# Four x chunks and half a rope table, each loaded as two partition halves from two DMA queues

## The chip, the cores and the metric

The kernel runs on one Trainium2 chip. One program runs on all 8 NeuronCores, each on its own slice of the positions. The metric is device time in microseconds of the slowest core, from a run of the whole program; a time is the median of several runs. Each core has TensorE (PE, matmuls), VectorE (DVE), ScalarE (ACT), GpSimd (POOL) and SyncE (SP). SP and ACT each issue DMA transfers on a queue of their own.

## The reference

The input x has 2 sequences of 1024 positions with 128 features, in fp32. Two gated layers follow one another:

```
xn = layernorm(x)
s  = attention(xn)          # q, k, v = xn Wq', xn Wk', xn Wv'; rope on q and k; softmax; Wo
g  = silu(ffn(xn))          # fp4 block-quantised inputs and weights: gate, up, down
x  = x + s * g
xn = layernorm(x)
s  = fast-weight attention over 2 steps per position (16 heads), then a layer norm
g  = silu(mixture of 4 experts, top 2)
x  = x + s * g
```

What matters here is the beginning: the layer norm of x, the projections of q and k, and rope, which multiplies q and k by a table of cosines and sines.

## The kernel before

A core computes one block of 128 positions of both sequences, but needs all 1024 positions of x as keys and values. The host rolls x and the rope table so that a core's own block is always the first. In SBUF x lies as X[128 positions of a block, 8 blocks, 2 sequences, 128 features]. It is worked on in four chunks of two blocks each: chunk n holds blocks 2n and 2n+1, 256 KB, 2 KB in each partition. The rope table, rope[128 features, cos/sin, 1024 positions], is loaded in two parts of 512 KB: the first 512 positions (rope_in[0]) and the rest (rope_in[1]).

Each engine has an instruction stream written out by hand, and streams meet only at semaphores. A DMA adds 16 to its semaphore when it has landed.

- SP (L231 to L244) issues, in this order: x chunks 0 and 2 (L234), the gate and up weights WGU (L235), the first rope part (L236), WD, WB, W1, rows, biases, W2, WO.
- ScalarE (L317 to L325) first issues x chunks 1 and 3 (L321), the attention weights WA (L322) and the second rope part (L323), then loads its function table (L325). Only then does it compute: normalise(n) (L331) writes the normalised tiles XN, copy_xnT(n) (L336) takes their transposes from PSUM, and a copy of the product WVO stands between them.
- VectorE waits for chunk 0, takes statistics (L504) and moments (L515) of chunks 0 and 1, computes nmr (L525) and two tiles of XN (L528), then the block maxima of its own block (L533). Here it waits for chunk 2 (x_in[2]) and mixes the statistics of chunk 2 with the quantisation of xq. Chunk 3 follows. Later it waits for q_done and rope_in[0] and multiplies q with the table (L592, L589), and k chunk by chunk (L609).
- GpSimd computes rstd by a power for each chunk (L268).
- TensorE runs 22 transposes of the identity with no use for their result (L933), then transposes chunk 0 (L944), waits for WA, multiplies Wv with Wo (L953), projects q (L956), transposes chunks 1 and 2, projects the keys of chunks 0 and 1 (L949), transposes chunk 3, then transposes xq (L968), and goes on with keys 2 and 3 and the scores (L974, L979).

The order on TensorE is fixed, so a wait in it stops all behind it:

```
transpose_xn(0)
pe.wait_ge(wa_in, 16)
mm(YY[:, 896:1024], WA[:, 4, :], WA[:, 5, :], ...)   # wvo
pe.wait_ge(xnT_ready, 1)
...                                                  # q
transpose_xn(1)
transpose_xn(2)
keys(0)
keys(1)
transpose_xn(3)
```

Of the kernel before, what the change touches and what calls it, by code (L numbers as in the profile page):

```python
# [7 lines left out]
P = 128  # L8
SEQS, SEQ, D = 2, 1024, 128
BLOCKS = SEQ // P  # L10
HALF = SEQ // 2
HB = BLOCKS // 2
CHUNKS = 4
# [16 lines left out]
def recurrent_d2_kernel(nc, x, w_attn0, w_gate_up, w_down, rope, w_qkvb, w_o, rows, w1, b1, w2, b2, out):  # L30
# [11 lines left out]
    with ctx:  # L42
        def sb(name, shape, dt=fp32):
            return ctx.enter_context(nc.sbuf_tensor(name, shape, dt))
# [4 lines left out]
        def sem(name):  # L49
            return ctx.enter_context(nc.semaphore(name))  # L50


        X = sb("X", [P, BLOCKS, SEQS, D])
# [5 lines left out]
        ROPE = XN_ROPE[:, 2 * SEQ:4 * SEQ].rearrange("p (m s) -> p m s", m=2)  # L59
# [118 lines left out]
        x_in = [sem(f"x_in{n}") for n in range(CHUNKS)]  # L178
        wgu_in, wd_in, wa_in = sem("wgu_in"), sem("wd_in"), sem("wa_in")
        rope_in = [sem(f"rope_in{h}") for h in range(2)]  # L180
# [43 lines left out]
        def by_seq(ap):  # L224
            return ap.rearrange("p (t k) -> p t k", t=SEQS)
# [2 lines left out]
            return ap.rearrange("p t d -> p (t d)")  # L228


        @block.sync  # L231
        def _(sp):
            for n in (0, 2):
                sp.dma_start(X[:, 2 * n:2 * n + 2, :, :], x[:, 2 * n:2 * n + 2, :, :]).then_inc(x_in[n], 16)  # L234
            sp.dma_start(WGU_ALL[:, :].rearrange("p (n c k) -> p n c k", n=2, c=3), w_gate_up).then_inc(wgu_in, 16)  # L235
            sp.dma_start(ROPE[:, :, 0:HALF], rope[:, :, 0:HALF]).then_inc(rope_in[0], 16)  # L236
            sp.dma_start(WD[:, :], w_down).then_inc(wd_in, 16)
            sp.dma_start(WB[:, :], w_qkvb).then_inc(wb_in, 16)
            sp.dma_start(W1[:, :].rearrange("p (e f) -> p e f", e=EXPERTS), w1.rearrange("e d f -> d e f")).then_inc(w1_in, 16)
            sp.dma_start(ROWS[:, :], rows).then_inc(rows_in, 16)  # L240
            sp.dma_start(B1[:, :], b1).then_inc(b1_in, 16)
            sp.dma_start(B2[:, :], b2).then_inc(b2_in, 16)
            sp.dma_start(W2[:, :, :], w2.rearrange("e (c p) d -> p (e c) d", p=P)).then_inc(w2_in, 16)
            sp.dma_start(WO[:, :, :], w_o).then_inc(wo_in, 16)  # L244
            for t in range(SEQS):
                sp.wait_ge(out_ready, t + 1)
                sp.dma_start(out[:, t, :], OUT[:, t, :]).then_inc(out_sent, 16)
            sp.wait_ge(out_sent, 16 * SEQS)
# [68 lines left out]
        @block.scalar  # L317
        def _(act):
            sc = nc.scalar
            for n in (1, 3):  # L320
                act.dma_start(X[:, 2 * n:2 * n + 2, :, :], x[:, 2 * n:2 * n + 2, :, :]).then_inc(x_in[n], 16)  # L321
            act.dma_start(WA[:, :, :], w_attn0).then_inc(wa_in, 16)  # L322
            act.dma_start(ROPE[:, :, HALF:SEQ], rope[:, :, HALF:SEQ]).then_inc(rope_in[1], 16)  # L323
            act.wait_ge(const_ready, 1)
            sc.activation(table[:, :], minus_half[:, 0:1], ACT.Exp)  # L325
# [159 lines left out]
        def _(dve):  # L485
# [3 lines left out]
            def mark(ins):  # L489
                steps[0] += 1  # L490
                ins.then_inc(dve_step, 1)
                return steps[0]
# [10 lines left out]
            def one_statistic(col):  # L503
                return v.bn_stats(st[:, col, :], X[:, col // 2, col % 2, :])  # L504

            def statistics(n):
                dve.wait_ge(x_in[n], 16)
                for col in range(4 * n, 4 * n + 4):
                    last = one_statistic(col)
                return mark(last)  # L510
# [21 lines left out]
            def block_max(q, src, b):  # L532
                return v.tensor_reduce(q[0][:, b], blocks(src), axis=X_AX, op=ALU.max, apply_absolute_value=True)  # L533
# [11 lines left out]
            def rounded(q, a, e):  # L545
                return v.scalar_tensor_tensor(a, q[4][:, e], 1.5 * STEP, a, ALU.max, ALU.subtract)

            spread(0, moments(0, statistics(0)))
            k = moments(1, statistics(1))
            normalise(0)  # L550
            spread(1, k)
# [5 lines left out]
            wd, bd, ed = WD[:, :], slice(0, FF0 // BLK), slice(0, FF0)  # L557
            dve.wait_ge(xn_dve, 2)
            k = mark(block_max(q_x, own, b))
            dve.wait_ge(x_in[2], 16)  # L560
            one_statistic(8)
            need(k)
            k = mark(block_scale(q_x, b))
# [9 lines left out]
            dve.wait_ge(x_sized, 1)  # L573
            k = mark(rounded(q_x, a, e))
            s3 = moments(3, statistics(3))
            normalise(2)
            spread(3, s3)
# [4 lines left out]


            dve.wait_ge(q_done, 1)
            dve.wait_ge(rope_in[0], 16)
            Q = HH[:, 0:512].rearrange("p (m t k) -> p m t k", m=2, t=SEQS)

            def swapped(m):
# [14 lines left out]
            def chunk(n):  # L603
                return slice(2 * n * P, 2 * n * P + 2 * P)

            def roped(n, table, dst):
                dve.wait_ge(k_done, n + 1)
                dve.wait_ge(rope_in[n // 2], 16)
                return v.tensor_tensor(dst[:, :, chunk(n)], by_seq(K_SLOTS[n]),  # L609
                                       ROPE[:, table, chunk(n)].unsqueeze(1).broadcast_to([P, SEQS, 2 * P]), ALU.mult)  # L610

            def cosine(n):
                roped(n, 0, KC).then_inc(kc_ready, 1)

            def sine(n):
                roped(n, 1, KS).then_inc(ks_ready, 1)
# [606 lines left out]
```

## Time and profile before

| | us |
|---|---|
| median of 3 runs | 81.8 |
| lowest, highest run | 81.66, 82.62 |
| the profiled execution, its own time | 81.48 |
| its span on the slowest core (core 5) | 79.7 |
| its span on the fastest core (core 3) | 76.2 |

The span is the time from the first to the last instruction of a core; the time of an execution is longer by what lies around it. The profile's page shows the slowest core. Engines there: PE is matmuls, PEld their weight loads, POOL is GpSimd, SPq and ACTq the issuing of DMAs by SyncE and ScalarE. The line PEclk gives the clock granted to TensorE in each fortieth of the span, in tenths of its full speed. L504 is line 504 of the kernel. A chain of waits is followed back from a late instruction to what released it, and so on to the start.

### The profile page before, as it was taken

How to read it: one execution, taken by the hardware profiler on the slowest of the kernel's cores; microseconds unless marked ns; L12 is line 12 of the kernel's file. 1: busy time of each engine (PE TensorE's matmuls, PEld its weight loads, DVE VectorE, ACT ScalarE, POOL GpSimd, SP SyncE). 2: the span in 40 equal slices, each digit the busy share in tenths (PEclk: the TensorE clock that was granted, in tenths of full speed). 3: DMA queues.
4: the chain of work that ended last, by engine and by line, in shares of the span. 5: the costliest groups of instructions: out<-in, count | busy, mean ns of one | idle time of the engine just before them, and what ended most of it. 6: DMA issues, size and time to landing. Idle time of an engine off the chain costs nothing.

```text
span 79.7 us, 1074 instructions; the slowest of 8 cores (76.2 to 79.7 us)
## 1 busy us (share of the span) xinstructions
PE 68.4 (86%) x337; PEld 48.7 (61%) x337; DVE 61.4 (77%) x185; ACT 41.5 (52%) x90; POOL 23.4 (29%) x30
## 2 busy tenths in 40 slices
PE   2992099999999999978997999999899999999700
PEld 2990067444644565767993444555699999899600
DVE  0005999975989989998857156999999999997970
ACT  0510179893610626898342699897944464346100
POOL 4000555786008321000020200835999000000230
PEclk9999955555999999999999999999999999999995
DMA  0899999999999400000000000000000000000011
GB/s 14 206 269 306 326 339 327 304 316 313 241 316 278 167 4 0 8 4 0 0 0 0 0 0 0 0 0 0 0 8 0 0 0 0 0 0 4 0 33 33
DMA packets 3485, 7.60 MB, mean 95 GB/s; under 512 B 404, under 2 KB 920, under 8 KB 3352
## 3 DMA queue, kind: packets, MB, share of 16 engines
q1 hardware_dynamic: 2776, 6.10, 25.5%
q10 hardware_dynamic: 704, 1.44, 5.8%
q8 instruction: 2, 0.03, 0.1%
q14 instruction: 3, 0.02, 0.1%
HBM read 7.41 MB, written 0.13 MB: 95 GB/s over the span
## 4 chain that ended last, share of the span: by engine, by line
PE 58%; DVE 21%; DMA 8%; ACT 6%; issue 2%; POOLq 1%; POOL 1%; DVEq 0%; ACTq 0%
PE R L1123 9%; PE R L1062 9%; DMA X<-in_x 8%; PE HH L1113 7%; DVE st L504 4%; PE R L944 3%; PE YY L1062 2%; PE HH L1024 2%; PE R L974 2%; PE R L979 2%; PE R L949 2%; PE HH L1062 2%; PE YY L949 2%; PE HH L949 2%; DVE mv L515 2%
## 5 line engine op out<-in xcount | busy, mean ns | idle before, releaser
L301 POOL TENSOR_TENSOR PRT<-KCS 128x1024 f32<-128x1024 f32 x4 | 9.4, 2368 | 7.8 <-DVE KCS L756 7.8
L1123 PEld LDWEIGHTS R<-W,hT 128*128 128x128 f32 x64 | 8.9, 191 | 0.9 <-ACT hT L471 0.4
L1123 PE MATMUL R<-W,hT 128*128 128x128 f32 x64 | 9.3, 276 | 0.0
L504 DVE BATCH_NORM_STATS2 st<-X 128x6 f32<-128x128 f32 x16 | 3.7, 277 | 6.8 <-DMA X<-in_x 6.8
L331 ACT ACTIVATE XN_ROPE<-X,nmr,rstd 128x128 f32<-128x128 f32 x14 | 5.9, 482 | 5.9 <-DVE nmr L525 5.9
L471 ACT ACTIVATE hT<-HH,B 128x256 f32<-128x256 f32 x14 | 6.2, 477 | 4.4 <-PE HH L1113 2.5
L1113 PE MATMUL HH<-x1T,W 128*128 128x256 f32 x28 | 8.2, 385 | 0.3 <-ACT hT L471 0.3
L1062 PE MATMUL R<-WB,x1T 128*128 128x512 f32 x16 | 7.5, 597 | 0.5 <-ACT x1T L412 0.5
L944 PE MATMUL R<-ident,XN_ROPE 128*128 128x128 f32 x16 | 4.5, 409 | 3.7 <-DVE XN_ROPE L528 3.6
L268 POOL TENSOR_TENSOR rstd<-ve,minus_half 128x4 f32<-128x4 f32 x4 | 4.3, 1066 | 9.6 <-DVE ve L520 9.6
L944 PEld LDWEIGHTS R<-ident,XN_ROPE 128*128 128x128 f32 x16 | 2.9, 197 | 6.6 <-DVE XN_ROPE L528 3.9
L933 PE MATMUL YY<-ident 128*128 128x128 f32 x22 | 4.9, 416 | 1.5 <-POOL ident L258 1.5
L756 DVE SCALAR_TENSOR_TENSOR KCS<-R,XN_ROPE 128x1024 f32<-128x1024 f32 x3 | 3.7, 1225 | 3.0 <-ACT XN_ROPE L444 3.0
L933 PEld LDWEIGHTS YY<-ident 128*128 128x128 f32 x22 | 4.6, 224 | 1.5 <-POOL ident L258 1.5
L310 POOL TENSOR_TENSOR rstd<-ve,minus_half 128x1 f32<-128x1 f32 x2 | 1.2, 587 | 14.4 <-DVE ve L886 14.4
L1113 PEld LDWEIGHTS HH<-x1T,W 128*128 128x128 f32 x28 | 4.4, 190 | 1.4 <-ACT hT L471 0.7
L1062 PEld LDWEIGHTS R<-WB,x1T 128*128 128x128 f32 x16 | 2.9, 190 | 3.8 <-issue 3.8
L296 POOL TENSOR_TENSOR rstd<-ve,minus_half 128x1 f32<-128x1 f32 x2 | 1.1, 561 | 13.0 <-DVE ve L732 13.0
L760 DVE TENSOR_REDUCE fs<-KCS 128x16 f32<-128x1024 f32 x4 | 4.8, 1212 | 0.0
L764 DVE TENSOR_REDUCE dots<-PRT 128x16 f32<-128x1024 f32 x4 | 4.7, 1196 | 0.0
L444 ACT ACTIVATE XN_ROPE<-XN_ROPE 128x1024 f32<-128x1024 f32 x4 | 4.2, 1054 | 0.1
L440 ACT ACTIVATE XN_ROPE<-R 128x1024 f32<-128x1024 f32 x3 | 3.1, 1019 | 2.1 <-PE R L1062 2.1
(224 smaller groups left out, 159.3 us busy)
## 6 DMA issues: line engine op xcount, KB each, us to landing
WB<-in_w_qkvb SPq DMA_DIRECT2D x1, 1546.0 KB, 15.5
W<-in_w SPq DMA_DIRECT2D x1, 1024.0 KB, 18.2
X<-in_x SPq DMA_DIRECT2D x2, 256.0 KB, 6.5
X<-in_x ACTq DMA_DIRECT2D x2, 256.0 KB, 6.7
XN_ROPE<-in_rope SPq DMA_DIRECT2D x1, 512.0 KB, 11.6
XN_ROPE<-in_rope ACTq DMA_DIRECT2D x1, 512.0 KB, 12.0
WO<-in_w_o SPq DMA_DIRECT2D x1, 512.0 KB, 18.3
WGU<-in_w_gate_up SPq DMA_DIRECT2D x1, 384.0 KB, 8.6
```

What stands on the lines that cost most here:

```text
L301: gp.tensor_tensor(PD[:, n, :], F[:, f0, :], F[:, f1, :], ALU.mult).then_inc(prod_ready, 1)
L331: sc.activation(XN[:, i, t, :], X[:, i, t, :], ACT.Identity, bias=nmr[:, col:col + 1], scale=rstd[:, col:col + 1]).then_inc(xn_act, 1)
L471: sc.activation(hT[:, f % 8, :], H[f], ACT.Gelu, bias=B1[:, f:f + 1]).then_inc(hT_ready, 1)
L504: return v.bn_stats(st[:, col, :], X[:, col // 2, col % 2, :])
L760: return mark(v.tensor_reduce(fs[:, n, :], by_head(F[:, n, :]), axis=X_AX, op=ALU.add))
L764: return mark(v.tensor_reduce(dots[:, n, :], by_head(PD[:, n, :]), axis=X_AX, op=ALU.add))
L933: tr(YY[:, 512:512 + P], ident[:, :], ident[:, :])
L944: last = tr(XT_SLOTS[n][:, (2 * t + i) * P:(2 * t + i + 1) * P], XN[:, 2 * n + i, t, :], ident[:, :])
L949: mm(K_SLOTS[n], WA[:, 2, :], XNT[:, :, 2 * n:2 * n + 2, :], start=True, stop=True).then_inc(k_done, 1)
L1062: return mm(R[:, m * 512:m * 512 + 512], x1T[:, t, :], WB[:, col + m * 512:col + m * 512 + 512], start=True, stop=True)
L1113: mm(H[f], W1[:, f * P:(f + 1) * P], x1T[:, :, :].rearrange("p t k -> p (t k)"), start=True, stop=True).then_inc(mlp1_done, 1)
L1123: last = mm(y, hT[:, f % 8, t * P:(t + 1) * P], W2[:, f, :], start=f == ex * FT, stop=f == (ex + 1) * FT - 1)
```

## The change

Each of the four x chunks is now loaded by two DMAs: partitions 0 to 63 by SP, partitions 64 to 127 by ScalarE, both counting on the chunk's own semaphore, which is therefore waited for at 32. All eight come first on their queues, in the order of the chunks. The first half of the rope table is divided in the same way; ScalarE issues its part behind WA and ahead of the second half of the table, which stays whole. Nothing else moves: the computing instructions of all engines are the same and in the same order.

```diff
+        LOW, HIGH = slice(0, P // 2), slice(P // 2, P)
+
+        def load_x(queue, n, rows):
+            queue.dma_start(X[rows, 2 * n:2 * n + 2, :, :], x[rows, 2 * n:2 * n + 2, :, :]).then_inc(x_in[n], 16)
+
+        def load_rope(queue, rows):
+            queue.dma_start(ROPE[rows, :, 0:HALF], rope[rows, :, 0:HALF]).then_inc(rope_in[0], 16)
+
         @block.sync
         def _(sp):
-            for n in (0, 2):
-                sp.dma_start(X[:, 2 * n:2 * n + 2, :, :], x[:, 2 * n:2 * n + 2, :, :]).then_inc(x_in[n], 16)
+            for n in range(CHUNKS):
+                load_x(sp, n, LOW)
             sp.dma_start(WGU_ALL[:, :].rearrange("p (n c k) -> p n c k", n=2, c=3), w_gate_up).then_inc(wgu_in, 16)
-            sp.dma_start(ROPE[:, :, 0:HALF], rope[:, :, 0:HALF]).then_inc(rope_in[0], 16)
+            load_rope(sp, LOW)
...
         @block.scalar
         def _(act):
             sc = nc.scalar
-            for n in (1, 3):
-                act.dma_start(X[:, 2 * n:2 * n + 2, :, :], x[:, 2 * n:2 * n + 2, :, :]).then_inc(x_in[n], 16)
+            for n in range(CHUNKS):
+                load_x(act, n, HIGH)
             act.dma_start(WA[:, :, :], w_attn0).then_inc(wa_in, 16)
+            load_rope(act, HIGH)
             act.dma_start(ROPE[:, :, HALF:SEQ], rope[:, :, HALF:SEQ]).then_inc(rope_in[1], 16)
...
-                dve.wait_ge(x_in[n], 16)
+                dve.wait_ge(x_in[n], 32)
...
-            dve.wait_ge(x_in[2], 16)
+            dve.wait_ge(x_in[2], 32)
...
-            dve.wait_ge(rope_in[0], 16)
+            dve.wait_ge(rope_in[0], 32)
...
-                dve.wait_ge(rope_in[n // 2], 16)
+                dve.wait_ge(rope_in[n // 2], (32, 16)[n // 2])
```

ScalarE's program from its start, before the change. Each row is an instruction, its line, what it writes and reads, the shape, and how often it stands in a row:

```order
L321 DMA X<-in_x 128x512 x2
L322 DMA WA<-in_w_attn 128x768
L323 DMA XN_ROPE<-in_rope 128x2x512
L325 ACT_TABLE_LOAD
L325 ACTIVATE table<-minus_half 128x1
L331 ACTIVATE XN_ROPE<-X,nmr,rstd 128x128 x2
```

The same place after the change:

```order
L234 DMA X<-in_x 64x512 x4
L330 DMA WA<-in_w_attn 128x768
L237 DMA XN_ROPE<-in_rope 64x2x512
L332 DMA XN_ROPE<-in_rope 128x2x512
L334 ACT_TABLE_LOAD
L334 ACTIVATE table<-minus_half 128x1
L340 ACTIVATE XN_ROPE<-X,nmr,rstd 128x128 x2
```

Two whole chunks became four halves, half a rope table came in behind WA, and the table load has three more issues ahead of it.

SyncE's program from its start, before the change:

```order
L234 DMA X<-in_x 128x512 x2
L235 DMA WGU<-in_w_gate_up 128x768
L236 DMA XN_ROPE<-in_rope 128x2x512
L237 DMA WD<-in_w_down 128x352
L238 DMA WB<-in_w_qkvb 128x3092
```

And after it:

```order
L234 DMA X<-in_x 64x512 x4
L243 DMA WGU<-in_w_gate_up 128x768
L237 DMA XN_ROPE<-in_rope 64x2x512
L245 DMA WD<-in_w_down 128x352
L246 DMA WB<-in_w_qkvb 128x3092
```

The bytes of x on this queue are the same as before, those of rope are half.

## Rows read from the trace of the kernel before

**Rows 1.** The page, part 2: busy tenths and granted clock in 40 slices, core 5.
```profile
PE   2992099999999999978997999999899999999700
...
PEclk9999955555999999999999999999999999999995
```

**Rows 2.** Spans of cores: first to last instruction, mean granted TensorE clock.
```profile
core 1: 78.1 us, clock 0.950
core 2: 78.8 us, clock 0.919
core 3: 76.2 us, clock 0.998
...
core 5: 79.7 us, clock 0.924
```

**Rows 3.** Chain of waits of core 5, 0 to 24 us: start us, us, what.
```profile
0.74 6.09 DMA X<-in_x
...
14.21 0.06 DVE nmr L525
...
18.17 1.71 PE YY L949 x2
...
20.36 0.22 PE YY L968 x2
20.57 0.86 PE R L949 x2
```

**Rows 4.** Chain of waits of core 2, 0 to 24 us.
```profile
1.66 10.38 DMA WA<-in_w_attn
...
16.29 1.71 PE HH L949 x2
...
19.48 0.22 PE YY L968 x2
```

**Rows 5.** Chain of waits of core 1, 0 to 24 us.
```profile
1.65 10.71 DMA WA<-in_w_attn
...
18.80 0.22 PE YY L968 x2
```

**Rows 6.** Stretches, four of core 5, four of core 1: last columns PEclk, DMA share, GB/s.
```profile
2.00:4.00 2.00, 2.00 (x11) 2.00 (x11) 0.00 (x0) 1.13 (x1) 0.00 (x0) 1.00 0.85 205
2.00:8.00 6.00, 4.40 (x21) 4.08 (x20) 1.12 (x8) 1.49 (x2) 0.00 (x0) 1.00 0.96 260
7.00:8.00 1.00, 0.00 (x0) 0.00 (x0) 0.97 (x8) 0.00 (x0) 0.00 (x0) 1.00 1.00 251
12.00:18.00 6.00, 5.89 (x15) 3.39 (x16) 5.23 (x25) 5.38 (x15) 4.41 (x5) 0.50 0.99 316
...
0.00:4.00 4.00, 2.48 (x12) 2.48 (x13) 0.00 (x0) 1.17 (x1) 0.95 (x11) 1.00 0.60 140
4.00:6.00 2.00, 2.00 (x12) 1.83 (x10) 1.51 (x10) 0.32 (x2) 0.01 (x1) 1.00 0.60 60
12.00:16.00 4.00, 3.60 (x14) 3.13 (x15) 2.96 (x14) 2.01 (x6) 2.20 (x4) 0.53 1.02 288
16.00:18.00 2.00, 2.00 (x9) 0.95 (x7) 1.70 (x5) 2.00 (x6) 1.88 (x2) 1.00 0.99 318
```

**Rows 7.** Timeline of core 1, 0 to 10 us: start us, us, engine, line, operation.
```profile
0.74 0.88 ACTq L321 DMA_DIRECT2D X<-in_x  x2
...
2.83 1.28 ACT L325 ACT_TABLE_LOAD   x1 [2.83 <-issue]
...
4.42 0.87 DVE L504 BATCH_NORM_STATS2 st<-X 128x6 f32<-128x128 f32 x4 [4.42 <-DMA X<-in_x]
...
7.25 0.88 ACT L331 ACTIVATE XN_ROPE<-X,nmr,rstd 128x128 f32<-128x128 f32 x2 [2.92 <-DVE nmr L525]
```

**Rows 8.** The page, part 6: DMA issues of core 5, KB each, us to landing.
```profile
WA<-in_w_attn ACTq DMA_DIRECT2D x1, 384.0 KB, 9.5
```

**Rows 9.** The rope table on core 1: what the engines that use it waited for.
```profile
  DMA XN_ROPE<-in_rope: 1.0, 1
```

## The prediction

> **What bounds the kernel now.** I read the page first, then the spans of all cores, then the chain of waits of each core, and last the stretches around the first microseconds. The page [rows 1] shows a TensorE that is busy nearly all the time, but also a granted clock that falls to half in the sixth to tenth of 40 slices, just when the kernel gets going. The spans [rows 2] differ by 3.5 us between cores that run one program on equal shapes: 76.2 us on core 3, 79.7 us on core 5. The measured time is that of the slowest core, so the question is what makes a core slow.
>
> The chains answer it. I take as a milestone the start of the transposes of xq on TensorE (L968), the last step before the score matmuls. On core 5 it starts at 20.36 us [rows 3], on core 2 at 19.48 [rows 4], on core 1 at 18.80 [rows 5]. Span less milestone is 59.3 us on all three (79.7 - 20.4, 78.8 - 19.5, 78.1 - 18.8). Behind the milestone the cores run alike; all that distinguishes them lies ahead of it, and so does all that this change touches.
>
> Ahead of it there are two kinds of chain. On core 5 (0 and 4 are like it) the chain begins with chunk 0 of x: issued at 0.74, landed at 6.83, then VectorE's statistics and moments of three chunks to nmr of chunk 2 at 14.21, then ScalarE and TensorE [rows 3]. On cores 1 and 2 (3, 6 and 7 are like them) it begins with the attention weights WA, landed at 12.36 and at 12.04 [rows 4, 5]: the product of Wv and Wo stands in TensorE's order ahead of the queries and of the transposes of chunks 1 and 2, so nothing of those starts before WA. From WA's landing to the milestone it takes 6.44 us on core 1 and 7.44 on core 2.
>
> The 1.0 us between these two is TensorE's speed. Core 2 spends 1.71 us on two key matmuls (L949), core 5 as well, where the row of L949 behind the milestone takes 0.86 for two [rows 3, 4]. The granted clock is 0.50 on core 5 from 12 to 18 us, the lower level of 1.2 GHz; core 1 has 0.53 from 12 to 16 us and 1.00 (2.4 GHz) from 16 to 18 [rows 6]. What the engine did before: it had run out of warm-up transposes and idled, on core 5 with no matmul at all from 7 to 8 us [rows 6], and on core 1 until WA landed.
>
> **The change, part by part.** (a) Chunk 0. Now it is the first 256 KB on SP's queue, beside chunk 1 on ScalarE's queue, and both share what flows. After, its halves are first on both queues, and chunk 1 comes behind both, so chunk 0 needs about half of the bytes that it needs now. On core 5 205 GB/s flow from 2 to 4 us [rows 6]: 262 KB are there at about 3.3 us. What lies between last byte and waiting engine I set at 0.3 to 0.4 us, an estimate from core 1: there 4 us at 140 GB/s are 0.56 MB by 4 us, a little more than the 0.52 MB of chunks 0 and 1, and VectorE starts chunk 0 at 4.42 [rows 6, 7]. So chunk 0 lands at about 3.6 instead of 6.83 on core 5, and some 0.8 us earlier on core 1. The bounds: not earlier than 3.0, not later than now.
>
> Why 6.83 on one core and 4.4 on another, with one program? The flow falters: on core 1 it is 140 GB/s over the first four microseconds and 60 over the next two [rows 6]. Chunk 0 had just landed there; on core 5 its last packets had not. A chunk 0 that asks for half the bytes is through before this on nearly all cores. That is where the gain lies: three cores lose their late start.
>
> (b) What is late next. With chunk 0 at 3.6, core 5's chain of 13.5 us from chunk 0 to milestone would reach it at 17.1, but WA takes over: it landed there at 1.65 + 9.5 = 11.15 [rows 8], which with 6.44 to 7.44 us gives 17.6 to 18.6. So core 5 leaves the last place, and cores 1 and 2 are the slowest: WA at 12.36 and 12.04 as today.
>
> (c) WA itself. Ahead of it on ScalarE's queue stood two chunks of 256 KB, now four halves of 128 KB: the same 512 KB, and the same on SP's queue. It is issued later: an issue of x takes 0.44 us (0.88 for two) [rows 7], so with two more WA's goes out at about 2.5 instead of 1.65. This costs nothing as long as the queue still holds bytes of x then, and it does: x is 1 MB, and about half of it had flowed by 4 us [rows 6]. What I can't see in the trace of before is at what rate transfers to half of the partitions run. Bounds from rows: at best as now (0, or 0.3 us gained should both queues fill more evenly); at worst the 205 GB/s of core 5's start for all of x, instead of the 260 that it averages from 2 to 8 us [rows 6]. 1.05 MB at 205 is 5.1 us, at 260 it is 4.0: 1.1 us for WA. I take 0.2, nearer to nothing, since both halves of the partitions are asked for at once.
>
> The Trainium skill speaks against this part. "SBUF — State Buffer", section "Door 1: The DMA port swizzle", says that partitions 0 to 63 reach only 8 of the 16 ports and gives 196 GB/s for such a transfer against 328 for 128 partitions, with 6% more for two at once; "DMA: Bandwidth & Descriptors", section "Rules for kernel authors", advises one transfer of 128 partitions over two of disjoint halves. By these figures x would take an estimated 5.0 us in place of 3.2, and WA would be 1.8 us late; with that the milestone would be at 21.3 and the time near 82.4, inside the third rival below. The rows so far only bear out that two queues share what there is.
>
> (d) ScalarE's other issues. It issues three transfers more ahead of its table load: two of x, 2 x 0.44 us, and half a rope, up to 0.7 (the issues of WA and rope fill the 1.18 us from 1.65 to 2.83). The load moves from 2.83 to about 4.4 and ends, with its 1.28 us, at 5.7 [rows 7]. It is first wanted for chunk 0's normalisation, 2.8 us behind the start of its statistics (4.42 to 7.25, rows 7), now at about 6.4. Hidden by 0.7 us; if that cover goes it costs the excess, on cores that then wait for WA anyway: nothing.
>
> (e) The waits. x_in[n] and rope_in[0] now ask for 32. Behind the wait for chunk 2 VectorE holds the scale of xq and nmr of chunk 1. Chunk 2 is now behind three quarters of x instead of all, so earlier by up to 0.5 us; chunk 3 is as before. Half of the rope table's first part moves to ScalarE's queue, where only WA is ahead of it: 256 KB fewer stand ahead of its end on SP, roughly 1 us. Core 1's VectorE waited 1.0 us for it [rows 9], which goes; it was hidden behind TensorE's 6.44 us there, so I count nothing. The second part gets 256 KB more ahead of it, a microsecond, and is wanted only by the cosine of chunk 2, behind the milestone: nothing.
>
> **The sum.** Slowest milestone: 20.36 (core 5) becomes 19.48 + 0.2 = 19.7 (core 2). Span 19.7 + 59.3 = 79.0. The profiled execution took 81.48 us with a span of 79.7, so 1.8 us lie around it: 80.8. The median of the runs, 81.8, stands 0.3 above the profiled one; carried from there the gain of 0.7 gives 81.1. I say 80.9, about 1% faster; this measurement tells about 2% from no change.
>
> **Rivals.** First, **faster than that**: TensorE's clock. If the low stretch starts and ends earlier on all cores, with the transposes of chunk 0, all go by core 1's 6.44: 12.36 + 6.44 + 59.3 + 1.8 = 79.9, and with WA as early as on core 5 on all, 78.7. For it: core 1 shows that case. Against: the gap that TensorE idles until WA gets longer, not shorter, from about 7.5 to 12 us. Chance 0.25.
>
> Second, **no change**: the late chunk 0 isn't a matter of its bytes but of single slow packets among them, which a halved chunk has too; or the change moves only who waits first, and a core with WA at 12.36 and a long low stretch gets to where core 5 is now (12.36 + 7.44 is 19.8, and two more key matmuls at 1.71 instead of 0.86 make 20.7). Time 81.5 to 82.0. Chance 0.20.
>
> Third, **slower**: the half-partition transfers flow so slowly that WA comes late. It decides from 0.9 us on (20.36 - 19.48): beyond that the time is above today's. With the bound of 1.1 us from (c), and as much again for the 0.5 MB of rope and the chunks behind one another, WA lands 2.2 us later: 19.48 + 2.2 + 59.3 + 1.8 = 82.8; with TensorE at the low level through both key matmuls and the transposes, 83.8. For it: every transfer is half as long and carries its own semaphore. Against: the runs are as long as before, 2 KB of a partition each. Chance 0.15.
>
> My own case, 80.2 to 81.4, has 0.40.
>
> **Chances and range.** Faster by over 2% is below 80.2: nearly all of the first rival, 0.24. Slower by over 2% is above 83.4: two thirds of the third rival, 0.10. The rest is 0.66. The range from 79.3 to 83.0 leaves out about 0.07 of the first rival and 0.11 of the third.
>
> **What would show it.** Right: VectorE's first statistics at 3.3 to 4.0 us on all eight cores; chains of all cores that begin with WA, at 10 to 12.6 us; spans closer together; the slowest milestone near 19.7 and 59.3 us behind it; the wait for the rope table gone. Wrong: WA beyond 13 us, or GB/s near 200 from 2 to 8 us (step c); chunk 0 still near 7 us on some core (step a); a low stretch that reaches past 19 us on a core with a late WA (second rival).

## The result and the profile after

The change makes the kernel slower: 83.03 us median of 20 runs (82.09 to 84.12). The kernel before, run beside it on the same chip, had a median of 82.52 us. Both medians also hold runs disturbed by a lower clock on one die; the ratio, which leaves those out, is 1.018 (95% interval 1.014 to 1.021). At 81.8 us that is 1.5 us more. The changed kernel was run three more times beside later experiments, and was slower each time: 1.026, 1.013 and 1.021.

The profiled execution took 82.85 us with a span of 81.1 on its slowest core. Spans and mean granted clocks of some cores after the change:

```profile
core 1: 79.1 us, clock 0.953
...
core 6: 78.3 us, clock 0.951
core 7: 81.1 us, clock 0.933
```

The fastest and the slowest core of before [rows 2] were 3.5 us apart, these are 2.8 apart, but all have moved up. The chain of waits of core 7, 0 to 26 us (start us, us, what), answers to [rows 3 to 5]:

```profile
0.74 0.58 ACTq L234
...
1.35 0.74 ACTq L234
...
3.40 11.71 DMA WA<-in_w_attn
...
15.15 0.80 PE YY L962 x2
15.95 1.71 PE HH L965 x4
17.66 1.57 PE R L953 x8
...
21.76 0.22 PE YY L977 x2
```

The milestone (transposes of xq, L968 before, L977 now) starts at 21.76 us instead of 20.36. What lies behind it is unchanged: 81.1 - 21.76 is 59.3 us, on core 1 79.1 - 19.86 is 59.2. The whole loss lies ahead of the milestone, and there in one piece: WA is issued at 3.40 us instead of 1.65 and lands at 15.1, where the latest landing before was 12.36 [rows 5]. On all eight cores the chain now begins with WA, whose latest landing on a core (15.1) is 2.75 us later than the latest before.

What happened in the first microseconds, from the timeline of core 7 (start us, us, engine, line, operation, idle time before and its releaser), beside [rows 7]:

```profile
0.74 2.43 SPq L234 DMA_DIRECT2D X<-in_x  x4
0.74 2.62 ACTq L234 DMA_DIRECT2D X<-in_x  x4
...
3.40 0.59 ACTq L330 DMA_DIRECT2D WA<-in_w_attn  x1
...
4.63 1.99 ACTq L332 DMA_DIRECT2D XN_ROPE<-in_rope  x1
4.94 0.87 DVE L513 BATCH_NORM_STATS2 st<-X 128x6 f32<-128x128 f32 x4 [4.94 <-DMA X<-in_x]
...
6.65 1.28 ACT L334 ACT_TABLE_LOAD   x1 [6.65 <-issue]
...
8.05 0.87 ACT L340 ACTIVATE XN_ROPE<-X,nmr,rstd 128x128 f32<-128x128 f32 x2
```

Four halves take 2.62 us to issue, 0.65 us each, where a whole chunk took 0.44: a half costs more of the engine's time than a whole. It isn't the shape of the half alone, as the issue of WA, itself unchanged, takes 0.59 us behind the halves and took 0.45 behind whole chunks. This row is core 1 before:

```profile
1.65 0.45 ACTq L322 DMA_DIRECT2D WA<-in_w_attn  x1
```

Chunk 0 is there at 4.94 us; on the eight cores its statistics start between 4.48 and 5.02. That is sooner on core 5 (6.85 before, 4.95 now), but later on cores 1, 3 and 6. Core 1, which started at 4.42 [rows 7], is now at 5.02:

```profile
5.02 0.87 DVE L513 BATCH_NORM_STATS2 st<-X 128x6 f32<-128x128 f32 x4 [5.02 <-DMA X<-in_x]
```

The page's part 6 (issues, KB each, us to landing) and the page's line of GB/s in 40 slices:

```profile
GB/s 0 206 112 192 258 245 266 249 404 372 276 331 321 230 182 18 8 4 0 0 0 0 0 0 0 0 0 0 0 8 0 0 0 0 0 0 4 0 32 32
...
XN_ROPE<-in_rope ACTq DMA_DIRECT2D x1, 512.0 KB, 19.0
...
WA<-in_w_attn ACTq DMA_DIRECT2D x1, 384.0 KB, 11.7
```

WA takes 11.7 us from issue to landing on this core, where it took 9.5 on core 5 before [rows 8] and 10.7 on core 1 [rows 5], though it starts 1.75 us later. The second half of the rope table takes 19.0.

### The profile page after: what moved, and what is told of

Read it like the earlier page. It is cut to its first block, busy times and chain, and to the rows that moved or that the text cites. A ratio compares the mean times of both kernels' runs of the same rounds, so it can differ in the third digit from the quotient of the medians.

```text
span 81.1 us, 1079 instructions; the slowest of 8 cores (78.3 to 81.1 us)
## 1 busy us (share of the span) xinstructions
PE 65.7 (81%) x337; PEld 47.7 (59%) x337; DVE 61.4 (76%) x185; ACT 41.6 (51%) x90; POOL 23.4 (29%) x30
## 4 chain that ended last, share of the span: by engine, by line
PE 56%; DMA 14%; DVE 11%; ACT 8%; ACTq 3%; issue 2%; POOLq 1%; POOL 1%; DVEq 0%
DMA WA<-in_w_attn 14%; PE R L1132 9%; PE R L1071 9%; PE HH L1122 7%; ACTq L234 3%; PE R L953 2%; PE YY L1071 2%; PE HH L1033 2%; PE R L983 2%; PE R L988 2%; PE R L958 2%; PE HH L1071 2%; PE HH L965 2%; ACT XN_ROPE L340 2%; DVE sg L552 2%
## 5 line engine op out<-in xcount | busy, mean ns | idle before, releaser
L942 PE MATMUL YY<-ident 128*128 128x128 f32 x22 | 4.4, 391 | 1.5 <-POOL ident L266 1.5
L962 PE MATMUL YY<-WA 128*128 128x128 f32 x2 | 0.8, 502 | 5.7 <-DMA WA<-in_w_attn 5.7
## 6 DMA issues: line engine op xcount, KB each, us to landing
WA<-in_w_attn ACTq DMA_DIRECT2D x1, 384.0 KB, 11.7
```

The source lines that it names most:

```text
L942: tr(YY[:, 512:512 + P], ident[:, :], ident[:, :])
```

## The experiments

A single profiled execution says little of a landing: chunk 0, loaded by the same instructions, landed at 5.7 us in the profile of before (mean over the cores), and in experiments that leave x alone at 7.7 (e1) and 6.8 (e10). So I go by the ratio of the runs first and use as landing the mean over all eight cores, from each core's own rows (issue plus time to landing). Kernels of one set ran on one chip, each beside the kernel before. A landing comes from one profiled execution for each kernel, on different chips, and the kernel before has only one such profile; three profiles of one kernel (e2) gave 11.8, 12.2 and 12.7 us for WA. Differences of less than about 1 us between single landings therefore show little.

**First set: which part is it?** One theory was that the halves of x delay WA, by their issue or by what flows; its rival that the divided rope table costs, by the transfer more on ScalarE's queue. e1 changes the kernel before, the others the changed kernel.

```diff
e1_rope_only (kernel before, x left whole):
-            sp.dma_start(ROPE[:, :, 0:HALF], rope[:, :, 0:HALF]).then_inc(rope_in[0], 16)
+            sp.dma_start(ROPE[0:P // 2, :, 0:HALF], rope[0:P // 2, :, 0:HALF]).then_inc(rope_in[0], 16)
...
+            act.dma_start(ROPE[P // 2:P, :, 0:HALF], rope[P // 2:P, :, 0:HALF]).then_inc(rope_in[0], 16)
e2_x_only (changed kernel, rope whole again):
-            load_rope(sp, LOW)
+            sp.dma_start(ROPE[:, :, 0:HALF], rope[:, :, 0:HALF]).then_inc(rope_in[0], 16)
...
-            load_rope(act, HIGH)
e3_by_block (changed kernel, a chunk divided into its two blocks of 128 columns, all 128 partitions each; rope as changed):
-            queue.dma_start(X[rows, 2 * n:2 * n + 2, :, :], x[rows, 2 * n:2 * n + 2, :, :]).then_inc(x_in[n], 16)
+            i = 2 * n + (rows is HIGH)
+            queue.dma_start(X[:, i, :, :], x[:, i, :, :]).then_inc(x_in[n], 16)
e4_even_odd (changed kernel; x and rope):
-        LOW, HIGH = slice(0, P // 2), slice(P // 2, P)
+        LOW, HIGH = slice(0, P, 2), slice(1, P, 2)
```

> The kernel before with only the rope table's first half divided over both queues; x is loaded in four whole chunks as before. Theory A (the halves of x cost the time: ScalarE issues four of them before WA, each taking about 0.6 us, and they flow slower, so WA lands about 1.8 us later): WA is issued at 1.65 and lands as before, at 9.8 to 12.4 us over the cores, and the time is that of before, ratio 0.995 to 1.005. Theory B (the rope half, which takes bandwidth beside WA and WGU, is what makes WA late): ratio 1.01 to 1.02.

> The changed kernel with the rope table's first half put back whole on SyncE's queue; the eight halves of x stay. Theory A (the halves of x cost the time): WA is issued near 3.4 us and lands at 12.4 to 15 us, ratio to before 1.012 to 1.022, as the whole change. Theory B (the rope half costs the time): ratio 0.99 to 1.00.

> The changed kernel, but a chunk of x is divided by its two blocks instead of by partitions: SyncE loads block 2n, ScalarE block 2n+1, each for all 128 partitions with 1 KB per partition. The number of transfers and their bytes are those of the changed kernel. Theory C (it is the 64 partitions: such a transfer is slower to issue, 0.6 us instead of 0.44, and flows slower): issues of x take 0.44 us or less, WA is issued by 2.6 us and lands 1 us or more earlier than after the change, ratio to before 0.99 to 1.005. Theory D (it is the number of transfers, each with its own cost whichever partitions it has): issues take 0.6 us, WA lands as late as after the change, ratio 1.012 to 1.025.

> The changed kernel, but the halves are the even and the odd partitions, for x and for the rope part, instead of the lower and the upper 64: 64 partitions in each transfer, 2 KB in each, spread over the whole range. Theory C1 (a transfer to the lower 64 partitions is slow because it reaches only a part of what writes into SBUF): x flows faster, the last chunk lands before 9 us, and WA lands 1 us or more earlier than after the change, ratio 1.00 to 1.01. Theory C2 or D (64 rows per transfer or the number of transfers is what costs): as the changed kernel, ratio 1.012 to 1.022.

Measured: e1 1.005 (1.000 to 1.010), e2 1.015 (1.006 to 1.024), e3 1.004 (0.996 to 1.011), e4 1.004 (0.997 to 1.011). The divided rope alone costs at most 1%. e4 keeps every issue of the change (WA goes out at 3.4 to 3.55 us, the halves of x take 2.43 to 2.77 us for four) and still stands near the kernel before, so neither the time of issue nor the 64 rows of a transfer is enough for the loss. At this point e2 looked as if lower and upper halves of x carried it. That reading fell later.

**Second set: is it WA's place, or the side?** Beside the changed kernel again (after_again), e5 issues WA behind two halves on ScalarE's queue instead of four, e7 does so with x divided by blocks and rope whole, and e8 lets both queues fetch from the same side at the same time.

```diff
e5_wa_third, e7_block_wa_third:
             for n in range(CHUNKS):
                 load_x(act, n, HIGH)
-            act.dma_start(WA[:, :, :], w_attn0).then_inc(wa_in, 16)
+                if n == 1:
+                    act.dma_start(WA[:, :, :], w_attn0).then_inc(wa_in, 16)
e8_same_side (SP; ScalarE the same with chunks 2 and 3):
-            for n in range(CHUNKS):
-                load_x(sp, n, LOW)
+            for side in (LOW, HIGH):
+                for n in (0, 1):
+                    load_x(sp, n, side)
```

> The changed kernel again, beside the next three on one chip. Its ratio to before should be 1.014 to 1.021 as measured, with WA landed at 12.4 to 15 us and every core's chain beginning with it. If it is 1.00 to 1.01 here, the ratios of the even-and-odd and by-block kernels (1.0035 each) would be a matter of the chip and not of how the chunks are divided.

> The changed kernel with WA issued on ScalarE's queue behind the halves of chunks 0 and 1 and ahead of those of chunks 2 and 3. Theory A (WA's landing is what sets the time of the changed kernel): WA lands 1.5 to 2.5 us earlier, near 11 us, chunk 3 up to 1.5 us later; the ratio to before falls to 0.99 to 1.00. Theory E (VectorE's chain from chunks 2 and 3, or TensorE's low clock, takes over at once): WA lands earlier and the ratio stays at 1.01 to 1.02.

> Chunks divided by block over both queues (128 partitions each), WA behind chunks 0 and 1, and the rope table's first half whole on SyncE's queue as before. Theory A with C (WA's landing sets the time, and transfers over all 128 partitions issue in 0.46 us and flow better): chunk 0 near 4.5 us, WA near 10.5, ratio to before 0.975 to 0.99, the best so far. Theory E (the late chunks or the clock take over): 0.995 to 1.005.

> The same eight halves of x as in the changed kernel in another order: SyncE loads the lower halves of chunks 0 and 1, then their upper halves; ScalarE the lower halves of chunks 2 and 3, then the upper. So both queues write the lower 64 partitions first, and then both the upper, instead of one side each. Chunk 0 is whole only behind three transfers. Theory C1 (a transfer to one side of the partitions is limited by that side): the flow from 2 to 6 us falls well below the 187 GB/s that the changed kernel has on average from 2 to 8, to 100 to 140, the last of x lands after 11.5 us, WA after 14.5, ratio 1.03 or more. Theory F (sides don't matter): the last of x and WA land as after the change, 10.0 and 13.5 us on average; only chunk 0 is late, by 2 to 3 us, ratio 1.015 to 1.03.

Measured: after_again 1.026 (1.018 to 1.033), e5 1.032 (1.022 to 1.040), e7 1.020 (1.011 to 1.029), e8 1.020 (1.008 to 1.033). Moving WA ahead does bring it sooner, in e5 to 9.8 us (mean) instead of 13.2, and makes the kernel no faster. The chain of core 0 in e5, 0 to 26 us, shows why:

```profile
2.87 10.33 DMA X<-in_x
...
15.30 0.33 DVE xq L556
...
22.54 0.22 PE YY L978 x2
```

All eight chains begin with a late chunk of x there; chunk 3 is landed at 12.8 us (mean) instead of 9.8. The bytes ahead of the milestone are the same, and here the order only picked who is last. In e7, too, all eight chains begin with a chunk of x. e8 doesn't hold chunk 0 fixed (it lands at 7.9 us, since it shares its queue with chunk 1's halves and the other queue works for chunks 2 and 3), so its ratio alone can't tell what the side costs. The flow can: with both queues on one side, 187 GB/s from 2 to 8 us (mean over the cores), where the four profiles of the changed kernel have 163 to 187. The fall to 100 to 140 that a limit by the side would give did not come. Whether fetching opposite sides at once costs anything is not settled by e8.

**Third set: twice the same, and dividing WA.** e4_again and after_third repeat on one chip. e10 is the kernel before with WA divided by columns between both queues; e11 has x divided by blocks, rope whole, and WA divided.

```diff
e10_wa_divided (SP, behind its x; ScalarE's part in place of WA whole; PE waits for 32):
+            sp.dma_start(WA[:, 3:6, :], w_attn0[:, 3:6, :]).then_inc(wa_in, 16)
             sp.dma_start(WGU_ALL[:, :].rearrange("p (n c k) -> p n c k", n=2, c=3), w_gate_up).then_inc(wgu_in, 16)
...
-            act.dma_start(WA[:, :, :], w_attn0).then_inc(wa_in, 16)
+            act.dma_start(WA[:, 0:3, :], w_attn0[:, 0:3, :]).then_inc(wa_in, 16)
```

> Even and odd partitions once more, now beside the changed kernel on one chip. If it is the side (lower or upper partitions on one queue) that costs, 0.3% over the kernel before as in the first run, and 1.2 to 2% under the changed kernel of the same chip. If the first run's difference was the chip's, both stand alike at about 1.8%.

> The changed kernel, as the run to compare with: 1.5 to 2.6% over the kernel before by either theory.

> The kernel before, with the attention weights divided between both queues by columns (all 128 partitions each, 192 KB each, right behind x and ahead of the gate weights). Theory: the milestone waits for the last byte of x and WA together, so 192 KB less of the gate weights ahead of them is worth 0.5 to 0.7 us of WA's landing at some 300 GB/s; the cores that start with chunk 0 do not gain, so 0 to 0.7 us, ratio 0.992 to 1.0. Rival: the weights are there sooner but the slowest core waits for chunk 0 (7.25 us before): 1.00. If the further transfer costs as the halves of x did: above 1.005.

> x divided by 128-column blocks with all partitions, rope whole, and WA divided by columns behind it. Theory: chunk 0 lands at 4.2 to 5.8 us on all cores as in the run by blocks, and WA some 0.6 us sooner than the 12.2 there; the last place goes from chunk 0 as well as from WA, so 0.5 to 1.2 us faster than the kernel before, ratio 0.985 to 0.995. Rival: what flows from 2 to 8 us falls as soon as x is divided in any way (187 against 212 GB/s), and the gain only pays for it: 1.00 to 1.005.

Measured: e4_again 1.002 (0.998 to 1.006) and after_third 1.013 (1.007 to 1.019) on one chip: even and odd partitions instead of lower and upper ones are worth 1.1%, at the same issues, for x and rope together. e10 0.996 (0.991 to 1.000), e11 0.993 (0.988 to 0.999). In e10 WA lands at 10.4 us instead of 11.2, and chains of seven cores begin with chunk 0; so in the kernel before WA and chunk 0 were close rivals for the last place, and taking one away is worth less than half a per cent. In e11 both are taken away (chunk 0 at 5.0, WA at 10.7), and it is the fastest here, by 0.7%. The interval of e10 reaches 1.000, so its gain is not clear of noise.

**Fourth set: the division of x alone, and WA's lateness taken away.** e2_again, e13 and e14 have rope whole and differ in how x is divided. e12 is the changed kernel with WA divided as in e10.

```diff
e13_block_x_only: e2_x_only with
+            queue.dma_start(X[:, 2 * n + (rows is HIGH), :, :], x[:, 2 * n + (rows is HIGH), :, :]).then_inc(x_in[n], 16)
e14_even_odd_x_only: e2_x_only with
+        LOW, HIGH = slice(0, P, 2), slice(1, P, 2)
e12_after_wa_divided: the changed kernel with
+            sp.dma_start(WA[:, 3:6, :], w_attn0[:, 3:6, :]).then_inc(wa_in, 16)
+            act.dma_start(WA[:, 0:3, :], w_attn0[:, 0:3, :]).then_inc(wa_in, 16)
```

> Only x divided into lower and upper partitions, rope whole, as the run to compare the next two with. If the halves of x carry the cost by themselves: 1.0 to 1.8% over the kernel before. If the first run's 1.5% (interval 0.6 to 2.4%) was mostly chance and the cost needs the divided rope too: 0 to 0.8%.

> x divided by blocks of 128 columns, all 128 partitions in each, rope whole. If it is the lower and upper partitions that cost: 0 to 0.5% over the kernel before, and at least 0.8% under the lower/upper x of the same chip. If dividing x costs in any way: alike, 1.0 to 1.5%.

> x divided into even and odd partitions, rope whole: 64 rows, and as late an issue of WA (3.4 us) as lower and upper halves. If the side costs: 0 to 0.5% over the kernel before. If 64 rows or the late issue cost: 1.0 to 1.8%, as the lower/upper x of the same chip.

> The changed kernel, with WA divided by columns between both queues right behind x. If the changed kernel loses its time because WA lands late, this takes the loss away: WA some 1 us earlier than 13.4 (mean over the cores), 1.0 to 1.3% under the changed kernel, so 1.000 to 1.008 of the kernel before. If the halves cost by late chunks 2 and 3 as much (x whole at 10 instead of 8.6 us), the chains then begin with x and it stays at 1.012 to 1.020.

Measured: e2_again 1.000 (0.995 to 1.005), e13 1.001 (0.997 to 1.005), e14 1.005 (1.001 to 1.010), e12 0.996 (0.991 to 1.000). The side theory for x falls: with rope whole, lower and upper halves of x cost nothing here. And e12 keeps all that the change did, divided x and divided rope, and the loss is gone. The slowest chain of it, core 4, 0 to 23 us:

```profile
3.56 9.25 DMA WA<-in_w_attn
...
12.85 0.80 PE YY L963 x2
...
20.39 0.22 PE YY L978 x2
```

WA is there at 12.8 us, on the slowest core of the changed kernel at 15.1. The changed kernel itself did not run on this chip; on three others it lost 1.3 to 2.6%. So the late landing of WA is what costs.

**Fifth set: x alone beside the whole change.** It asks whether the 1.5% of e2 was the chip's.

> The changed kernel once more, beside the next one on one chip: 1.3 to 2.6% over the kernel before, if its loss does not hang on the chip.

> Only x divided into lower and upper partitions, rope whole, for the third time (1.5%, then 0.0%). If the divided rope, whose upper half goes ahead on the queue of WA's side and shares what flows while WA is on its way, is the part that costs: 0 to 0.8% over the kernel before and at least 0.8% under the changed kernel. If the difference between the two earlier runs was the chip's: as the changed kernel, 1.3% or more.

Measured: after_fourth 1.021 (1.016 to 1.027), e2_third 0.996 (0.990 to 1.001), on one chip. Made whole again, the rope table takes the loss away entirely. The slowest cores of both, after_fourth's core 6 first (chain of waits, 0 to 23 us), then e2_third's core 2:

```profile
3.56 11.45 DMA WA<-in_w_attn
...
21.82 0.22 PE YY L977 x2
```

```profile
3.29 10.03 DMA WA<-in_w_attn
...
20.52 0.22 PE YY L976 x2
```

**The sum of it.** WA's landing in us, mean over eight cores, from one profile of each run, and in brackets the ratio to the kernel before. The first column gives in brackets when WA was issued. e5, e7, e8, e10 and e11 are left out, as they also move or divide WA or change the order of x:

| x \ rope's first half | whole | lower/upper | even/odd |
|---|---|---|---|
| whole (WA issued at 1.65) | 11.2 (1) | 12.4 (1.005) | |
| by blocks (2.62) | 11.5 (1.001) | 12.2 (1.004) | |
| even/odd (3.4) | 12.2 (1.005) | | 12.3, 12.4 (1.004, 1.002) |
| lower/upper (3.4) | 12.7, 12.2, 11.8 (1.015, 1.000, 0.996) | 13.5, 13.2, 13.6, 13.4 (1.018, 1.026, 1.013, 1.021) | |
| the same, WA divided | | 11.5 (0.996) | |

Two delays of WA of about 1 us each add up. One comes with x in 64-partition halves, whichever: 12.2 on the mean instead of 11.2, with 11.5 for blocks. It rests on the single profile of the kernel before, so its size is rough. The other comes with rope in lower and upper halves: 0.6 to 1.2 us more in the second column than in the first (on the one chip that had both, 13.4 against 11.8); in even and odd halves 0.1 to 0.2. Up to some 12.4 us on the mean the time hardly responds. My reading, not tested by itself, is that chunk 0, which is at 4.6 to 5.5 us instead of 5.7 to 7.7, gives back as much on the cores that start with it (and where x is whole, those cores hold the last place). Only both delays together pass that: 13.4 us, 2% slower. It shows more plainly on the core where WA is latest, since the slowest core sets the time: 15.0 to 15.2 us in all four profiles of the changed kernel, 12.4 to 13.8 in all others of the table with WA whole.

What goes with the divided rope shows in what flows from 8 to 14 us. Core 3 of before, of the changed kernel, of e2_again, of e3_by_block and of e4_again, one after the other (stretch, busy us of PE, PEld, DVE, ACT and POOL, PEclk, DMA share, GB/s):

```profile
8.00:14.00 6.00, 4.55 (x17) 3.66 (x17) 5.90 (x31) 4.85 (x13) 3.87 (x5) 1.00 0.98 318
```

```profile
8.00:14.00 6.00, 2.15 (x8) 1.56 (x9) 5.59 (x29) 3.54 (x10) 3.55 (x4) 0.62 1.04 272
```

```profile
8.00:14.00 6.00, 2.02 (x7) 1.52 (x8) 5.35 (x31) 3.34 (x9) 2.03 (x2) 0.64 1.04 352
```

```profile
8.00:14.00 6.00, 3.11 (x11) 2.45 (x11) 4.87 (x26) 4.34 (x11) 3.52 (x4) 0.63 0.99 269
```

```profile
8.00:14.00 6.00, 2.19 (x7) 1.51 (x7) 4.34 (x27) 3.58 (x10) 2.39 (x3) 0.53 1.03 310
```

Averaged over the cores: 327 GB/s before, 324 to 344 in the five kernels with rope whole whose order is otherwise that of the change (e2 three times, e13, e14); 278 to 291 in all nine with rope in lower and upper halves (the changed kernel four times, e1, e3, e5, e8, e12); 320 and 312 with even and odd ones. The DMA engines are as busy throughout (share 1.01 to 1.06) and move an eighth less. Of this stretch, some 4.2 to 5.4 us lie ahead of WA's landing. At 325 instead of 282 GB/s they carry 0.18 to 0.23 MB more, an estimated 0.6 to 0.8 us at the lower rate: most of the delay in the table. That the lower flow is what delays WA is argued from this agreement; no run changed the flow alone. In e12, where the flow is as low (282), WA divided lands early enough all the same.

## Why the prediction was wrong

It said 1% faster, 80.9 us, range 79.3 to 83.0; it is 1.8% slower. The third rival happened, with a chance of 0.15: WA comes late, the last place doesn't leave WA, and its price of 82.8 us was near. It had 1.1 us for x and as much again for rope; about 1.0 and up to 1.2 came. Two thirds of its chance were put above 83.4 us, though its own price lay under that.

- **The frame** held. The milestone with 59.3 us behind it carried all the difference, in every kernel here whose chain passes it: 79.6 - 20.39 is 59.2 in e12.
- **Step (a)**, chunk 0: right for the cores that were late, short in size, and wrong for core 1. It landed at 4.8 us on the mean, within 0.6 us on all cores, not at 3.6; on core 1, where 0.8 us were to be gained, it came 0.6 us later. The flow was as assumed (206 GB/s from 2 to 4 us on core 5, so 0.41 MB by 4 us), but VectorE had chunk 0, 0.26 MB, only at 4.95. What had flowed by then may in part have been chunk 1's; no view shows which. The faltering flow doesn't explain the late chunk 0 of core 5 before either: at 260 GB/s from 2 to 8 us [rows 6] about 1.3 MB had flowed by 7 us, more than all of x, and chunk 0 landed at 6.83.
- **Step (b)**: right as to who is last. No chain begins with chunk 0 any more; WA takes over.
- **Step (c)**, the one that failed: WA was to land 0.2 us later, at most 1.1. It landed 2.2 us later on the mean (13.4 of four profiles against 11.2) and 2.75 on the slowest core. Three terms of it were wrong. A half was priced at a chunk's 0.44 us of issue and takes 0.65, so WA went out at 3.40 instead of 2.5. "This costs nothing as long as the queue still holds bytes of x" is not borne out: the landing is later where the issue is later, 11.2, 11.5 and 12.2 us at 1.65, 2.62 and 3.4. That it is the issue and not the flow of halves was not separated: from 2 to 8 us 212 GB/s flow before, 197 in e13, 158 to 186 in e2 and e14. And the divided rope was left out of this step's sum for WA, though its halves flow while WA does: about 1 us, the larger surprise.
- **The bound of (c)**: 1.1 us was taken from one core's two rates, 205 and 260 GB/s. What x cost came near it (1.0), by luck: on the mean over the cores 212 GB/s flowed before and 187 after, both below the rates of core 5. For rope this step had no bound; only the third rival priced it.
- **The sentence of the skill in (c)**. Its estimate, WA 1.8 us late and a time near 82.4, came nearer than mine. The Trainium skill ("SBUF — State Buffer", section "Door 1: The DMA port swizzle") names the lower 64 partitions as reaching half of the ports; the 6% for two at once stands on the same page, in the section "Can I just issue two DMAs to hit both halves?". For rope the traces agree in direction: lower and upper halves move 278 to 291 GB/s, even and odd ones 312 to 320. For x they don't: e2 costs nothing in two of three runs, e14 lands WA as late as e2, and e8, with both queues on one side, keeps a flow of 187 GB/s. I had weighed it down because both sides are asked for at once. That is the case for rope too.
- **Step (d)**: the issues took longer, so the table load starts at 6.65 us on core 7, not at 4.4. More than half of that is the issue of the rope table's second part, 1.99 us where core 1 before took 0.67. It ends at 7.93, and the first normalisation starts at 8.05, where its input was ready at 7.58 + 0.17: some 0.3 us late, on a core that waits for WA. Nothing, as said, but by luck rather than by the cover of 0.7.
- **Step (e)**: the rope wait of 1.0 us on core 1 [rows 9] is gone there; core 0 has one of 3.3 us, and its chain still begins with WA. The second part of the table was to be a microsecond later; it is 8 (23.1 against 14.8 us on the mean), and "nothing" is wrong too. In e4_again, where WA is sooner, core 0's chain ends up with it:

```profile
4.89 19.00 DMA XN_ROPE<-in_rope
23.88 0.03 issue
...
23.98 0.06 DVE KCS L618
```

 There it is the next to decide, at a span of 79.5 us, about today's.
- **The first two rivals**: faster by clock did not occur; the granted clock of the slowest core was low from 12 to 18 us (0.50, at the lower level of 1.2 GHz), as on core 5 before [rows 6], after a TensorE that had waited for WA. The second, another gets to where core 5 was, is what the times of e1, e3 and e4 look like.

Open stays why lower and upper halves of the rope table move less while those of x don't show it (no run had x in lower and upper halves with rope in even and odd ones); why the second part of the rope table lands as late with even and odd halves (22.4 and 23.1 us) as with lower and upper ones, though more flows; and the 1.5% of e2's first run, which two further runs (1.000, 0.996) don't bear out.

## What to carry to other kernels

Before you divide a load between queues, sum up for each engine the issues that go ahead of what the critical path takes next: here WA, not x. Price a half at its own issue, not at half or at a whole one's. What can be divided with gain is the transfer that is last, over all partitions (WA by columns: 0.4%, with an interval that reaches zero; with x by blocks 0.7%), and a delay under the slack of a rival chain is hidden until a second one is added, so test parts both alone and together.

## What the runs showed of the hardware

- Among the transfers of x at the head of a queue, a DMA to 64 partitions of 2 KB took 0.56 to 0.87 us to issue, one to 128 partitions of 2 KB 0.38 to 0.46, one to 128 partitions of 1 KB as much (four in 1.84, with the gaps between them). Even and odd partitions cost as lower and upper ones: 2.43 and 2.62 us for four. The next transfer, WA, unchanged over 128 partitions, took 0.59 to 0.61 us behind four halves and 0.45 behind whole chunks or blocks.
- With 512 KB of rope in lower and upper halves on two queues, the core's DMA engines were as busy and moved 278 to 291 GB/s from 8 to 14 us, where it was 324 to 344 with it whole and 312 to 320 in even and odd halves.
- With that half table divided, the transfer behind it on ScalarE's queue landed at 19.5 to 23.1 us (means over the cores) instead of 14.3 to 15.9; this holds for even and odd halves too.
